# Node weights beside the scatter, and the flag read early, in a fused early-fusion network kernel on one core

## The chip, the cores and the metric

The kernel runs on one NeuronCore of a Trainium2 chip. The core has a matrix engine (PE, with its weight loads shown as PEld), a vector engine (DVE), an activation engine (ACT), GpSimd (POOL) and SyncE (SP, which here only issues DMAs). Each runs its own instruction stream; they meet in semaphores. The metric is device time of one execution in microseconds, median of several runs.

## What is computed

Four layers over a hidden state `h` of shape (2, 1152, 64), each with a token mixer and a feed-forward part, with layer norms between. The change touches the feed-forward part of layer 2: a graph attention network (GAT) routes tokens to 4 experts. Cut to that:

```python
h = (x_flat @ W_gat).reshape(M, HEADS, NUM_EXPERTS)      # M = 2304 nodes, 4 x 4
src = concatenate([edge_index[0], arange(M)])            # own edges are appended
dst = concatenate([edge_index[1], arange(M)])
e = leaky_relu((h*att_src).sum(-1)[src] + (h*att_dst).sum(-1)[dst], 0.2)
ee = exp(e - segment_max(e, dst)[dst])
denom = segment_sum(ee, dst)
agg = segment_sum(h[src] * (ee / (denom[dst] + 1e-16))[:, :, None], dst) + b_gat
scores = layernorm(agg, gamma, beta).mean(over heads)
top-2 of 4 experts -> softmax gates -> out = sum over experts of gate * mlp(x)
```

The edge list has 262144 random edges over 16384 node numbers, of which 2304 exist here. A number beyond the end is clamped on the gather side (so many edges have the last node as source) and dropped on the scatter side.

## The kernel before, in words

Tokens lie on the 128 partitions in 18 columns (`NT` = 18). The edges between existing nodes are few: they are picked from the list early in the kernel into 48 slots for each partition (`SLOTS`), handled in 24 groups of 2 (`GN` = 24). A node's own edge and the edges that come from the last node are not handled as edges: their contribution is one formula for all nodes, with the number of last-node edges of each node, `n_last`. That number is made by products of one-hots (`onehots` on DVE, `count` on PE) that run between the groups of the scatter.

`edge_pass(it)` exists on every engine. Its first half is the gather: PE spreads indices and gathers node rows (`spread`, `gather`), DVE masks and reduces them (`mask`, `select`), POOL folds. Then the edge terms are computed. The second half is the scatter: DVE and POOL make outer products (`spread_out`), ACT makes one-hots (`lo_onehots`), PE sums them in PSUM bank 7 (`scatter`), which later is read as `sums`. At its start DVE writes an integer `flag` (L1283): whether edges are left for which the 48 slots did not do.

After pass 0 each of PE, DVE and ACT loads the flag into a register and takes a branch over a loop with further passes: L1856-1862 on PE, L1362-1370 on DVE, L685-691 on ACT. With these inputs the loop is skipped. The body of the loop holds the code of a whole pass once more, with register indices.

The order of work is the written order of each engine's stream; there is no planner. Around the change it is:

- PE: last `scatter` and `count`; `join_counts` (L1844-1852, waits for `counts_used`, which DVE's copy of `pair_counts` gives); wait for the flag, read, branch; a matmul that spreads the last node's row over the partitions (L1863); wait for `node_shift_ready`; three steps `hidden(n)` of the experts' first layer (L1908); wait for `sums_read`; a fourth step; `gates_turn(1)`, which waits for the gates.
- DVE: copies of `pair_counts` (L1359) and `n_last` (L1361); read, branch; copy of `last_node` (L1375); weights of own and last-node edges (L1376-1382); wait for ACT's exponential; denominators (L1387-1393); numerators (L1403-1406); norm (`narrow_norm`, L818-825); two rounds of `pick` for the top 2 (L1196); gates (L1424-1444).
- ACT: last `lo_onehots`; read, branch; wait for `node_shift_ready`; exponential of the node weights (L693); three steps of Gelu on PE's hidden steps (`mlp4_step`, L695); square root for the norm (`root`, L697); an exponential for the gates (L700).

`link(x)` gives instruction x a semaphore and waits for it on the same engine, so the engine's stream does not go on before x is done.

Of the kernel before, what the change touches and what calls it, by code (L numbers as in the profile page):

```python
# [8 lines left out]
P = 128  # L9
# [82 lines left out]
def build(nc, xT, txt, gammaT, edges, weights, out):  # L92
    ctx = ExitStack()
    with ctx:
# [96 lines left out]
        def hold(engine, semaphore, value, alone=False):  # L191

            engine.wait_ge(semaphore, value)
            if alone:
                nc.vector.memset(held[:, sites[0]:sites[0] + 1], 0.0)
                sites[0] += 1
# [261 lines left out]
        def _(act):  # L458
# [223 lines left out]
                        lo_onehots(4 * r + u, u)  # L682

            edge_pass(0)
            act.wait_ge(flag_ready, 1)  # L685
            more = act.value_load(flag[0:1, 0:1], min_val=0, max_val=1)
            with act.If(more > 0):
                with act.Fori(1, PASSES) as it:
                    more = act.value_load(flag[0:1, bass.ds(it - 1, 1)], min_val=0, max_val=1)
                    with act.If(more > 0):  # L690
                        edge_pass(it)
            act.wait_ge(node_shift_ready, 1)
            nc.scalar.activation(node_w[:, 0, :, :, :], node_w[:, 1, :, :, :], ACT.Exp).then_inc(node_exp_ready, 1)  # L693

            for n in range(AHEAD):  # L695
                mlp4_step(n)
# [66 lines left out]
        def _(dve):  # L763
# [3 lines left out]
            def bc(ap, n):  # L767

                return ap.unsqueeze(ap.ndim).broadcast_to(list(ap.shape) + [n])
# [508 lines left out]
            def edge_pass(it):  # L1278
# [2 lines left out]
                hold(dve, rest_turned, it + 1, reg)  # L1281
                linked(it, V.tensor_reduce(small[0:1, 8:9], ps[0:1, 4, CH:CH + P], AX.X, ALU.max))
                V.tensor_scalar(flag[:, bass.ds(it, 1)], small[0:1, 8:9], 1.0, None, ALU.min).then_inc(flag_ready, 1)  # L1283

                def mask(g, u, first=False):

# [56 lines left out]
                def four_groups(r, first=False):  # L1343

                    for h in range(2):
                        for s in range(0 if reg else 1, 2):
                            spread_out(4 * r + (2 * h + s), 2 * h + s, first=first)
                        if not reg:
                            onehots(2 * r + (EARLY + h), h)

                four_groups(0, first=not reg)
                with dve.Fori(1, GN // 4) as r:
                    four_groups(r)
                hold(dve, scattered, it * GN + GN, reg)
                assert steps[0] == PASS_STEPS, steps

            edge_pass(0)
            dve.wait_ge(counted, COUNTS)
            V.tensor_copy(pair_counts[:, :], ps[:, 4, 0:2 * NHI]).then_inc(counts_used, 1)  # L1359
            dve.wait_ge(counts_joined, 1)  # L1360
            V.tensor_copy(n_last[:, :], ps[:, 4, CH:CH + NT]).then_inc(counts_used, 1)  # L1361
            dve.wait_ge(counts_used, 2)  # L1362
            more = dve.value_load(flag[0:1, 0:1], min_val=0, max_val=1)
            with dve.If(more > 0):
                with dve.Fori(1, PASSES) as it:
                    more = dve.value_load(flag[0:1, bass.ds(it - 1, 1)], min_val=0, max_val=1)
# [3 lines left out]
                        edge_pass(it)  # L1370


            own, far, top = node_w[:, 1, 0, :, :], node_w[:, 1, 1, :, :], node_w[:, 2, 0, :, :]
            dve.wait_ge(last_ready, 1)
            link(V.tensor_copy(last_node[:, :], ps[:, 5, 0:FEAT]))  # L1375
            link(V.tensor_tensor(own, table[:, 0:E2, :], dst_score, ALU.add))  # L1376
            link(V.tensor_tensor(far, dst_score, bc(last_node[:, 0:E2], NT), ALU.add))
            link(V.tensor_tensor(top, dst_score, bc(score_max[:, :], NT), ALU.add))
            for x in (own, far, top):
                link(V.scalar_tensor_tensor(x, x, 0.2, x, ALU.mult, ALU.max))  # L1380
            link(V.tensor_tensor(own, own, top, ALU.subtract))
            V.tensor_tensor(far, far, top, ALU.subtract).then_inc(node_shift_ready, 1)
            dve.wait_ge(node_exp_ready, 1)
            own, far = node_w[:, 0, 0, :, :], node_w[:, 0, 1, :, :]
            den, rden = node_w[:, 1, 0, :, :], node_w[:, 1, 1, :, :]
            dve.wait_ge(counts_used, 2)
            link(V.tensor_tensor(far, far, n_last[:, :].unsqueeze(1).broadcast_to([P, E2, NT]), ALU.mult))  # L1387
            sums = ps[:, 7, 0:FEAT * NT].rearrange("p (f t) -> p f t", t=NT)
            link(V.tensor_tensor(den, own, far, ALU.add))
            link(V.tensor_tensor(den, den, sums[:, 0:E2, :], ALU.add))  # L1390

            link(V.scalar_tensor_tensor(den, den, 1e-16, den, ALU.mult, ALU.add))
            link(V.reciprocal(rden, den))

            def four(x):
                return x.rearrange("p (h e) t -> p h e t", e=4)

            def per_head(x):
                return x.unsqueeze(2).broadcast_to([P, E2, 4, NT])

            a0 = T1[:, :, :, :].rearrange("p k b d -> p (k b d)")[:, 0:16 * NT].rearrange("p (f t) -> p f t", t=NT)
            a1 = T1[:, :, :, :].rearrange("p k b d -> p (k b d)")[:, 512:512 + 16 * NT].rearrange("p (f t) -> p f t", t=NT)
            link(V.tensor_tensor(four(a0), four(table[:, E2:FEAT, :]), per_head(own), ALU.mult))  # L1403
            link(V.tensor_tensor(four(a1), four(bc(last_node[:, E2:FEAT], NT)), per_head(far), ALU.mult))
            link(V.tensor_tensor(a0, a0, a1, ALU.add))
            V.tensor_tensor(a0, a0, sums[:, E2:FEAT, :], ALU.add).then_inc(sums_read, 1)
            dve.wait_ge(sums_read, 1)
            link(V.tensor_tensor(four(a0), four(a0), per_head(rden), ALU.mult))
# [120 lines left out]
        def _(pe):  # L1529
# [255 lines left out]
            def edge_pass(it):  # L1785
# [14 lines left out]
                def gather(g, s, first=False):  # L1800
                    pe.wait_ge(oht_ready, it * GN + g + 1)
                    if not first:
                        pe.wait_ge(product_step, (it * GN + g) * 2 - 2)
                    for t in range(GRP):
                        for i, (a, b) in enumerate(((0, 16), (16, FEAT))):
                            for k in range(3):
                                last_mm = MM(ps[:, 2 * s + t, a * NT:b * NT], turned_oh[s][:, (i * GRP + t) * P:(i * GRP + t + 1) * P],  # L1807
                                             parts[:, k, a:b, :].rearrange("p f t -> p (f t)"), start=k == 0, stop=k == 2)
                    last_mm.then_inc(gathered, 1)
# [12 lines left out]
                spread(GN - 1, 1)  # L1822
                gather(GN - 2, 0)
                gather(GN - 1, 1)

                def scatter(g, u, half_g=None):
                    if fresh and u % 2 == 0:
# [9 lines left out]
                with pe.Fori(0, GN // 4) as r:  # L1837
                    for h in range(2):
                        for s in range(2):
                            scatter(4 * r + (2 * h + s), 2 * h + s, 2 * r + h)  # L1840
                        if fresh:
                            count(2 * r + (EARLY + h), h)

            def join_counts():  # L1844

# [5 lines left out]
                                     start=t == 0, stop=t == 1, skip_group_check=True)  # L1851
                last_mm.then_inc(counts_joined, 1)

            edge_pass(0)
            join_counts()
            pe.wait_ge(flag_ready, 1)  # L1856
            more = pe.value_load(flag[0:1, 0:1], min_val=0, max_val=1)
            with pe.If(more > 0):
                with pe.Fori(1, PASSES) as it:
                    more = pe.value_load(flag[0:1, bass.ds(it - 1, 1)], min_val=0, max_val=1)  # L1860
                    with pe.If(more > 0):
                        edge_pass(it)
            MM(ps[:, 5, 0:FEAT], ident[:, P - 1:P].broadcast_to([P, P]), table[:, 0:FEAT, NT - 1], start=True, stop=True).then_inc(last_ready, 1)  # L1863


            def hidden(n):
                c, j = n // E2, n % E2
                if n >= 2:
# [35 lines left out]
                    last = nc.tensor.transpose(ps[:, 2, j * P:(j + 1) * P], out_channels(c)[:, j * P:(j + 1) * P], ident)  # L1904
                last.then_inc(mlp_out[3], 1)

            pe.wait_ge(node_shift_ready, 1)
            for n in range(AHEAD):  # L1908
                hidden(n)
            pe.wait_ge(sums_read, 1)  # L1910
# [248 lines left out]
```

## Time and profile before

| | |
|---|---|
| median of 3 runs | 631.1 us (630.46 to 632.36) |
| profiled execution | 631.09 us, of which span 629.3 us |
| mean granted TensorE clock | 0.78 |
| PE / PEld busy | 388.4 / 217.8 us (62% / 35% of the span) |
| DVE busy | 431.8 us (69%) |
| ACT busy | 262.0 us (42%) |
| POOL busy | 79.4 us (13%) |
| DMA, kind "instruction" | 31 packets, 0.38 MB |

Busy time is what an engine spends in its own instructions; reads of registers, branches and waits are not in it. The span is the profiled part of the execution. The table says that no engine is busy throughout; where the change acts, what counts is the chain of waits between 430 and 462 us.

### The profile page before, as it was taken

How to read it: one execution, taken by the hardware profiler on the slowest of the kernel's cores; microseconds unless marked ns; L12 is line 12 of the kernel's file. 1: busy time of each engine (PE TensorE's matmuls, PEld its weight loads, DVE VectorE, ACT ScalarE, POOL GpSimd, SP SyncE). 2: the span in 40 equal slices, each digit the busy share in tenths (PEclk: the TensorE clock that was granted, in tenths of full speed). 3: DMA queues.
4: the chain of work that ended last, by engine and by line, in shares of the span. 5: the costliest groups of instructions: out<-in, count | busy, mean ns of one | idle time of the engine just before them, and what ended most of it. 6: DMA issues, size and time to landing. Idle time of an engine off the chain costs nothing.

```text
span 629.3 us, 7210 instructions
## 1 busy us (share of the span) xinstructions
PE 388.4 (62%) x2295; PEld 217.8 (35%) x2296; DVE 431.8 (69%) x1075; ACT 262.0 (42%) x546; POOL 79.4 (13%) x54
## 2 busy tenths in 40 slices
PE   5995535838230034976044884897368678766997
PEld 2223335323020033424033663554122345544332
DVE  0888986997998965979975598996756455542000
ACT  2002224635832041643001785772445356732554
POOL 0000540310012000003000353552000000000000
PEclk9998655857756575997565798799669799966999
DMA  8900000000000000000000000000000000000001
GB/s 347 406 2 0 1 0 1 2 1 0 0 2 0 0 1 0 1 1 2 0 0 0 2 0 0 0 0 2 2 0 2 0 1 1 1 1 2 0 14 25
DMA packets 7343, 12.83 MB, mean 20 GB/s; under 512 B 4112, under 2 KB 4112, under 8 KB 6928
## 3 DMA queue, kind: packets, MB, share of 16 engines
q1 hardware_dynamic: 7312, 12.45, 5.2%
q8 instruction: 15, 0.25, 0.2%
q14 instruction: 16, 0.13, 0.1%
HBM read 11.84 MB, written 0.59 MB: 20 GB/s over the span
## 4 chain that ended last, share of the span: by engine, by line
PE 34%; DVE 21%; issue 9%; ACT 5%; POOL 3%; POOLq 0%; DVEq 0%; ACTq 0%
PE ps L1560 5%; PE ps L1833 4%; PE ps L1578 4%; DVE SA L1177 4%; POOL G L435 3%; DVE SA L1178 3%; PE ps L1538 2%; DVE SA L1180 2%; PE ps L1947 2%; PE ps L1744 2%; PE ps L1987 2%; PE ps L1735 1%; PE ps L1976 1%; DVE st L789 1%; PE ps L1896 1%
## 5 line engine op out<-in xcount | busy, mean ns | idle before, releaser
L511 ACT ACTIVATE G<-ps,weights_sb 128x384 f32<-128x384 f32 x96 | 50.3, 578 | 40.4 <-PE ps L1563 29.7
L1538 PE MATMUL ps<-weights_sb,X 128*128 128x128 f32 x63 | 15.2, 425 | 64.8 <-DVE X L809 64.8
L1560 PE MATMUL ps<-XF,weights_sb 64*128 64x384 f32 x192 | 47.3, 576 | 0.3 <-DVE st L1132 0.3
L1744 PE MATMUL ps<-weights_sb,SA 128*128 128x128 f32 x54 | 11.0, 356 | 55.3 <-DVE SA L1180 55.3
L479 ACT ACTIVATE T<-XC 128x384 f32<-128x384 f32 x27 | 14.0, 521 | 72.5 <-DVE XC L790 72.4
L1578 PE MATMUL ps<-G,weights_sb 128*64 128x384 f32 x192 | 42.5, 522 | 1.4 <-ACT G L511 1.4
L1833 PE MATMUL ps<-G 128*128 128x360 f32 x96 | 35.0, 508 | 10.8 <-POOL G L447 10.7
L1526 DVE TENSOR_TENSOR H<-ps,H 128x384 f32<-128x384 f32 x3 | 1.7, 558 | 49.7 <-PE ps L1585 49.7
L1538 PEld LDWEIGHTS ps<-weights_sb,X 128*128 128x128 f32 x63 | 12.5, 225 | 66.2 <-issue 43.3
L960 DVE TENSOR_TENSOR gam<-gam,digit_values 128x864 bf16<-128x864 bf16 (+1 forms) x30 | 32.8, 1137 | 0.0
L1807 PE MATMUL ps<-parts,ring 128*128 128x72 bf16 (+1 forms) x288 | 28.2, 251 | 4.4 <-ACT ring L651 4.0
L1744 PEld LDWEIGHTS ps<-weights_sb,SA 128*128 128x128 f32 x54 | 9.9, 267 | 56.5 <-DVE SA L1180 56.5
L1177 DVE SCALAR_TENSOR_TENSOR SA<-SA,powers 128x2 f32<-128x2 f32 (+14 forms) x44 | 24.8, 563 | 3.9 <-ACT SA L612 2.1
L1833 PEld LDWEIGHTS ps<-G 128*128 128x128 f32 x96 | 18.2, 202 | 20.8 <-ACT G L675 10.8
L997 DVE TENSOR_TENSOR ring<-ps,gam 128x512 f32<-128x512 f32 x32 | 20.6, 686 | 6.8 <-PE ps L1614 6.3
L1807 PEld LDWEIGHTS ps<-parts,ring 128*128 128x128 bf16 x288 | 21.0, 102 | 11.9 <-issue 4.0
L1560 PEld LDWEIGHTS ps<-XF,weights_sb 64*128 64x128 f32 x192 | 16.3, 204 | 25.2 <-ACT G L511 16.6
L447 POOL TENSOR_TENSOR G<-PR,PT 128x720 f32 (+1 forms) x12 | 21.4, 1784 | 20.8 <-PE ps L1833 14.5
L435 POOL TENSOR_TENSOR G<-G 128x360 f32<-128x360 f32 x24 | 21.0, 877 | 22.2 <-DVE G L1296 22.2
L1294 DVE TENSOR_TENSOR G<-ps,PT 128x576 f32<-128x576 f32 x24 | 18.1, 754 | 8.3 <-PE ps L1807 7.5
L647 ACT ACTIVATE ring<-ps,weights_sb 128x512 bf16<-128x512 f32 x24 | 16.4, 682 | 15.9 <-PE ps L1796 15.6
L1728 PE MATMUL ps<-weights_sb,Z 128*128 128x128 f32 x27 | 6.5, 427 | 22.1 <-DVEq L1444 11.6
(412 smaller groups left out, 977.6 us busy)
## 6 DMA issues: line engine op xcount, KB each, us to landing
gam<-gammaT SPq DMA_DIRECT2D x2, 2048.0 KB, 13.1
G<-edges SPq DMA_DIRECT2D x2, 1024.0 KB, 11.9
weights_sb<-weights SPq DMA_DIRECT2D x1, 1385.0 KB, 15.8
weights_sb<-weights SPq DMA_DIRECT2D x1, 955.5 KB, 13.2
weights_sb<-weights SPq DMA_DIRECT2D x1, 900.0 KB, 12.0
weights_sb<-weights SPq DMA_DIRECT2D x1, 867.0 KB, 12.2
out<-H SPq DMA_DIRECT2D x6, 96.0 KB, 1.8
XF<-xT SPq DMA_DIRECT2D x1, 512.0 KB, 4.2
```

The lines of the kernel that those rows point to most:

```text
L435: nc.gpsimd.tensor_tensor(product[u][:, :, :, 0:NT // 2], product[u][:, :, :, 0:NT // 2], product[u][:, :, :, NT // 2:NT], ALU.add).then_i ...
L447: nc.gpsimd.tensor_tensor(outer[u], e_w[:, at, :].unsqueeze(3).broadcast_to([P, GRP, FEAT, NT]), dst_hi_oh[:, at, :].unsqueeze(2).broadcas ...
L511: nc.scalar.activation(held_hidden(n, b), hidden_bank(n, b), func, bias=bias[:, j:j + 1]).then_inc(g_ready[m], 1)
L960: V.tensor_tensor(onehot, pairs[:, at, :].unsqueeze(2).broadcast_to(shape), digit_values[:, 0:width, :].unsqueeze(1).broadcast_to(shape), ...
L997: V.tensor_tensor(ring[:, u % 4, :], ps[:, u % 4, :], gam[:, j, th * 512:(th + 1) * 512], ALU.mult).then_inc(decay_ready, 1)
L1177: link(V.scalar_tensor_tensor(SA[:, :, dst], SA[:, :, src], p0, SA[:, :, dst], ALU.mult, ALU.add))
L1538: last = nc.tensor.transpose(ps[:, c, j * P:(j + 1) * P], blk(src, BC * c + j), ident)
L1560: last = MM(hidden_bank(n, b), w(w1, own[b])[:, j * P:(j + 1) * P], XF[own[b], at], start=True, stop=gate is None)
L1578: last = MM(ps[own[b], OUT_BANK[c], 0:CH], w(w2)[:, j * D:(j + 1) * D], held_hidden(n, b), start=j == 0 and not bias, stop=j == J - 1)
L1744: last = MM(ps[:, c, j * P:(j + 1) * P], x[:, at:at + P], m, start=i == 0, stop=i == len(pairs) - 1)
L1807: last_mm = MM(ps[:, 2 * s + t, a * NT:b * NT], turned_oh[s][:, (i * GRP + t) * P:(i * GRP + t + 1) * P], parts[:, k, a:b, :].rearrange("p ...
L1833: last_mm = MM(ps[:, 7, 0:FEAT * NT], dst_lo_oh[u][:, t, :], outer[u][:, t, :, :].rearrange("p f t -> p (f t)"), start=False, stop=False, ...
```

## The change

It does four things.

1. The last node's matmul on PE moves from behind the branch to ahead of the scatter of pass 0.
2. PE and DVE wait for the flag and load it into a register inside pass 0: PE ahead of the scatter, DVE right after it wrote it. The branch itself stays where it was. ACT's read stays at its branch.
3. The weights of own and last-node edges (up to the exponential's input) become a function `node_weights` that DVE runs after its last piece of the scatter, ahead of the wait for `scattered`. ACT's exponential goes ahead of its read and branch. What of denominators and numerators needs no `sums` goes ahead of DVE's branch.
4. PE's hidden steps wait for `counts_used` instead of `node_shift_ready`.

```diff
@@ ACT
             edge_pass(0)
+            act.wait_ge(node_shift_ready, 1)
+            nc.scalar.activation(node_w[:, 0, :, :, :], node_w[:, 1, :, :, :], ACT.Exp).then_inc(node_exp_ready, 1)
             act.wait_ge(flag_ready, 1)
             more = act.value_load(flag[0:1, 0:1], min_val=0, max_val=1)
             with act.If(more > 0):
...
-            act.wait_ge(node_shift_ready, 1)
-            nc.scalar.activation(node_w[:, 0, :, :, :], node_w[:, 1, :, :, :], ACT.Exp).then_inc(node_exp_ready, 1)
@@ DVE, edge_pass
                 V.tensor_scalar(flag[:, bass.ds(it, 1)], small[0:1, 8:9], 1.0, None, ALU.min).then_inc(flag_ready, 1)
+                first_more = None
+                if not reg:
+                    dve.wait_ge(flag_ready, 1)
+                    first_more = dve.value_load(flag[0:1, 0:1], min_val=0, max_val=1)
...
                 with dve.Fori(1, GN // 4) as r:
                     four_groups(r)
+                if not reg:
+                    node_weights()
                 hold(dve, scattered, it * GN + GN, reg)
                 assert steps[0] == PASS_STEPS, steps
+                return first_more
...
+            def node_weights():
+
+                own, far, top = node_w[:, 1, 0, :, :], node_w[:, 1, 1, :, :], node_w[:, 2, 0, :, :]
+                dve.wait_ge(last_ready, 1)
+                link(V.tensor_copy(last_node[:, :], ps[:, 5, 0:FEAT]))
+                link(V.tensor_tensor(own, table[:, 0:E2, :], dst_score, ALU.add))
+                link(V.tensor_tensor(far, dst_score, bc(last_node[:, 0:E2], NT), ALU.add))
+                link(V.tensor_tensor(top, dst_score, bc(score_max[:, :], NT), ALU.add))
+                for x in (own, far, top):
+                    link(V.scalar_tensor_tensor(x, x, 0.2, x, ALU.mult, ALU.max))
+                link(V.tensor_tensor(own, own, top, ALU.subtract))
+                V.tensor_tensor(far, far, top, ALU.subtract).then_inc(node_shift_ready, 1)
@@ DVE, after pass 0
             V.tensor_copy(n_last[:, :], ps[:, 4, CH:CH + NT]).then_inc(counts_used, 1)
+            own, far = node_w[:, 0, 0, :, :], node_w[:, 0, 1, :, :]
+            den, rden = node_w[:, 1, 0, :, :], node_w[:, 1, 1, :, :]
+            dve.wait_ge(node_exp_ready, 1)
+            link(V.tensor_tensor(four(a0), four(table[:, E2:FEAT, :]), per_head(own), ALU.mult))
             dve.wait_ge(counts_used, 2)
-            more = dve.value_load(flag[0:1, 0:1], min_val=0, max_val=1)
+            link(V.tensor_tensor(far, far, n_last[:, :].unsqueeze(1).broadcast_to([P, E2, NT]), ALU.mult))
+            link(V.tensor_tensor(den, own, far, ALU.add))
+            link(V.tensor_tensor(four(a1), four(bc(last_node[:, E2:FEAT], NT)), per_head(far), ALU.mult))
+            link(V.tensor_tensor(a0, a0, a1, ALU.add))
             with dve.If(more > 0):
...
@@ PE, edge_pass
                 gather(GN - 1, 1)
+                first_more = None
+                if fresh:
+                    MM(ps[:, 5, 0:FEAT], ident[:, P - 1:P].broadcast_to([P, P]), table[:, 0:FEAT, NT - 1], start=True, stop=True).then_inc(last_ready, 1)
+                    pe.wait_ge(flag_ready, 1)
+                    first_more = pe.value_load(flag[0:1, 0:1], min_val=0, max_val=1)
@@ PE, after pass 0
-            edge_pass(0)
+            more = edge_pass(0)
             join_counts()
-            pe.wait_ge(flag_ready, 1)
-            more = pe.value_load(flag[0:1, 0:1], min_val=0, max_val=1)
...
-            MM(ps[:, 5, 0:FEAT], ident[:, P - 1:P].broadcast_to([P, P]), table[:, 0:FEAT, NT - 1], start=True, stop=True).then_inc(last_ready, 1)
...
-            pe.wait_ge(node_shift_ready, 1)
+            pe.wait_ge(counts_used, 2)
             for n in range(AHEAD):
                 hidden(n)
```

The same operations go away behind DVE's branch (L1373-1389 and L1403-1405).

## Rows read from the trace of the kernel before

**Rows 1.** The page, part 4: shares of the chain that ended last, by engine.

```profile
PE 34%; DVE 21%; issue 9%; ACT 5%; POOL 3%; POOLq 0%; DVEq 0%; ACTq 0%
```

**Rows 2.** The chain in order of time, 436 to 462: start us, us, what.

```profile
437.06 0.43 PE ps L1849 x8
437.50 4.28 issue
```

**Rows 3.** Timeline 430 to 462: start, us, engine, line, operation [idle before <- releaser].

```profile
432.98 1.46 DVE L960 TENSOR_TENSOR gam<-gam,digit_values 128x864 bf16<-128x864 bf16 x2
...
436.78 0.23 DVE L1359 COPY pair_counts<-ps 128x72 f32<-128x72 f32 x1 [2.33 <-PE ps L1716]
...
437.55 0.18 DVE L1361 COPY n_last<-ps 128x18 f32<-128x18 f32 x1 [0.54 <-PE ps L1849]
...
442.23 0.18 DVE L1375 COPY last_node<-ps 128x20 f32<-128x20 f32 x1 [4.50 <-PE ps L1863]
...
444.31 0.23 DVE L1382 TENSOR_TENSOR PR<-PR 128x72 f32<-128x72 f32 x1
...
444.60 5.11 PE L1871 MATMUL ps<-XF,weights_sb 64*128 64x384 f32 x16 [2.41 <-DVE PR L1382]
...
444.93 0.23 DVE L1387 TENSOR_TENSOR PR<-PR,n_last 128x72 f32<-128x72 f32 x1 [0.39 <-ACT PR L693]
...
445.47 0.23 DVE L1390 TENSOR_TENSOR PR<-PR,ps 128x72 f32<-128x72 f32 x1
...
446.64 0.46 DVE L1403 TENSOR_TENSOR T<-table,PR 128x288 f32<-128x288 f32 x1
...
448.61 0.46 DVE L1408 TENSOR_TENSOR T<-T,PR 128x288 f32<-128x288 f32 x1
...
451.25 0.45 DVE L823 TENSOR_REDUCE st<-T 128x18 f32<-128x288 f32 x1
```

**Rows 4.** Timeline of ACT, 427 to 452.

```profile
429.06 0.42 ACT L675 ACTIVATE G<-ring 128x256 f32<-128x256 bf16 x1 [0.33 <-PE ps L1833]
444.58 0.32 ACT L693 ACTIVATE PR<-PR 128x144 f32<-128x144 f32 x1 [15.10 <-DVE PR L1382]
...
446.30 1.05 ACT L521 ACTIVATE G<-ps,weights_sb 128x384 f32<-128x384 f32 x2
...
450.14 1.28 ACT L493 ACT_TABLE_LOAD   x1
451.74 0.31 ACT L493 ACTIVATE st<-st,eps 128x18 f32<-128x18 f32 x1 [0.32 <-DVE st L823]
```

**Rows 5.** Timeline 461 to 470, PE's first transposes of the gates.

```profile
461.32 2.18 PE L1728 MATMUL ps<-weights_sb,Z 128*128 128x128 f32 x9 [11.61 <-DVEq L1444]
```

**Rows 6.** DMA, 437.5 to 441.7: GB/s in 40 slices; queues: packets, MB, share.

```profile
GB/s 0 0 0 0 0 0 0 0 0 0 0 0 0 156 0 0 0 0 0 0 0 78 0 0 0 0 0 0 0 0 0 0 0 0 0 0 0 0 0 0
...
q8 instruction: 1, 0.02, 2.1%
q14 instruction: 1, 0.01, 0.8%
```

**Rows 7.** DMA, 429.4 to 435.

```profile
GB/s 0 0 0 0 0 0 0 0 0 0 0 0 59 0 0 0 0 0 0 0 0 0 0 0 0 0 0 0 0 0 0 0 0 0 0 0 0 0 0 0
...
q14 instruction: 1, 0.01, 0.6%
```

**Rows 8.** Timelines of PE (383 to 397) and DVE (343 to 392).

```profile
395.61 2.16 PE L1833 MATMUL ps<-G 128*128 128x360 f32 x3 [10.70 <-POOL G L447]
...
350.94 0.76 DVE L1294 TENSOR_TENSOR G<-ps,PT 128x576 f32<-128x576 f32 x1 [5.14 <-PE ps L1807]
```

**Rows 9.** Busy by window: us, PE, PEld, DVE, ACT, POOL, granted clock, DMA, GB/s.

```profile
445.00:449.00 4.00, 4.00 (x14) 1.55 (x14) 3.69 (x10) 3.31 (x5) 0.00 (x0) 0.52 0.00 0
```

**Rows 10.** DMA, 441.7 to 444.1.

```profile
GB/s 0 0 0 0 0 0 0 0 0 0 0 0 273 137 0 0 0 0 0 0 0 0 0 0 0 0 0 0 0 0 0 0 0 0 0 0 0 0 0 0
...
q8 instruction: 1, 0.02, 2.9%
```

More of the change, by code:

```diff
@@ L1353, in edge_pass, with four, per_head @@
                     four_groups(r)
+                if not reg:
+                    node_weights()
                 hold(dve, scattered, it * GN + GN, reg)
                 assert steps[0] == PASS_STEPS, steps
-            edge_pass(0)
+                return first_more
+            a0 = T1[:, :, :, :].rearrange("p k b d -> p (k b d)")[:, 0:16 * NT].rearrange("p (f t) -> p f t", t=NT)
+            a1 = T1[:, :, :, :].rearrange("p k b d -> p (k b d)")[:, 512:512 + 16 * NT].rearrange("p (f t) -> p f t", t=NT)
+            def four(x):
+                return x.rearrange("p (h e) t -> p h e t", e=4)
+            def per_head(x):
+                return x.unsqueeze(2).broadcast_to([P, E2, 4, NT])
+            def node_weights():
[10 more added lines that the diff above has]
+            more = edge_pass(0)
             dve.wait_ge(counted, COUNTS)
@@ L1370, in _ @@
                         edge_pass(it)
[L1373 to L1387, printed above, removed]
             sums = ps[:, 7, 0:FEAT * NT].rearrange("p (f t) -> p f t", t=NT)
-            link(V.tensor_tensor(den, own, far, ALU.add))
             link(V.tensor_tensor(den, den, sums[:, 0:E2, :], ALU.add))
@@ L1393, in _ @@
             link(V.reciprocal(rden, den))
[L1395 to L1405, printed above, removed]
             V.tensor_tensor(a0, a0, sums[:, E2:FEAT, :], ALU.add).then_inc(sums_read, 1)
@@ L1842, in edge_pass @@
                             count(2 * r + (EARLY + h), h)
+                return first_more
             def join_counts():
@@ L1852, in join_counts @@
                 last_mm.then_inc(counts_joined, 1)
-            edge_pass(0)
+            more = edge_pass(0)
             join_counts()
-            pe.wait_ge(flag_ready, 1)
-            more = pe.value_load(flag[0:1, 0:1], min_val=0, max_val=1)
             with pe.If(more > 0):
```

## The prediction

> **What bounds the kernel now.** I read the page first, for the chain that ended last: its shares are spread over PE, DVE and ACT, and 9% of the span is "issue", time in which an engine waited for nothing that the profile shows [rows 1]. No engine is the bound of the whole; the kernel is a row of stages, and what this change is worth is read between the last scatter and the gates. There the chain has one long "issue" piece: 4.28 us from 437.50, right after the eight matmuls of `join_counts` [rows 2]. That is where PE reads the flag (L1857), branches over the further passes (L1858), and then issues the small matmul of the last node (L1863). The timeline shows what stands behind it: DVE copied `n_last` at 437.55 and did nothing for 4.50 us, until the copy of `last_node` at 442.23, which waits for that matmul; the nine operations of node weights follow back to back from 442.23 to 444.54, then ACT's exponential, then DVE's weights, sums, norm and top-2 up to the gates [rows 3, 4]. PE takes up the gates' transposes at 461.32 the moment DVE is done [rows 5], so a microsecond won on DVE before that is a microsecond of the kernel.
>
> What is the 4.28 us? The DMA view of the same stretch has two packets of kind "instruction", 16 KB on one queue and 8 KB on another, starting at 437.5 + 13.5 slices x 0.105 = 438.9 and 437.5 + 21 x 0.105 = 439.7 [rows 6]. Their shares give how long they took: 2.1% of 16 x 4.2 us is 1.41 us, 0.8% is 0.54 us. ACT took the same branch earlier: its last one-hot ended at 429.48 [rows 4], and an 8 KB packet follows at 429.4 + 12 x 0.14 = 431.1 [rows 7]. So each engine that takes the branch fetches code, and waits: PE 1.43 us to the packet, 1.41 in it, and 1.44 more until its matmul. The register read is somewhere in the first 1.43 us; it is not the bulk.
>
> [...]
>
> **The change part by part.** All times are of the profiled execution (629.3 us of span, 631.09 us in all; the median of the runs is 631.1, so the two can be used as one).
>
> 1. The last node's matmul goes ahead of the scatter, as do PE's wait for the flag and its read. PE is idle for 10.70 us there, before 395.61 [rows 8]. Cost 0: the matmul with its hand-over (442.23 - 441.78 = 0.45 us [rows 2, 3]) and a read that is under 1.43 us (4.28 us if all of the stall were the read) fit in it. Were the cover gone, both would be paid in full.
>
> 2. DVE reads its flag right after writing it, ahead of the first `mask`. It is idle for 5.14 us there, until the first gather is done at 350.94 [rows 8]. The read is between 0 and 4.5 us (all of DVE's idle at 437.7); I take 0.3, as it is inside the 1.43 us ahead of PE's packet together with the issue of the transfer. Hidden at either end; were there no cover, 0.3.
>
> 3. `node_weights` runs after DVE's last one-hots, which end at 434.44, and its queue then holds the wait for `scattered`. Nine operations take 444.54 - 442.23 = 2.31 us [rows 3]. They end at 436.80; DVE was idle for 2.33 us before the copy at 436.78 [rows 3]. So they fit almost to the tick: `pair_counts` is later by 0.05 us. Nothing else is queued there: the onehots and outer products that PE needs are all issued before. They are off the path now: 2.31 us saved, and the 0.45 us of matmul and hand-over before them.
>
> 4. ACT's exponential starts at about 436.84 and takes 0.32 us: done at 437.16, before DVE asks for it. The 0.39 us of that wait are gone.
>
> 5. DVE goes on from `n_last` (437.59 + 0.18, 0.04 late): `own` x table 0.49, `far` 0.27, `den` 0.27, `a1` 0.49, `a0 + a1` 0.49 (444.93 to 445.47 for two narrow ones, 446.64 to 448.61 for four wide ones [rows 3]). 437.79 + 2.01 = 439.80. Before, the same five stood behind the branch; their time is only moved ahead of it, but they don't hide the fetch: the branch comes after them in program order.
>
> 6. DVE's branch. Before, from 437.73: packet at 439.7 (1.98), 0.54 in it, and if the rest is like PE's 1.44, resumption at 441.7; that is 3.96 us, of which the read was part. Bounds: not under 2.5 - 1.4 = 1.1 (packet landed, read taken out at its most), not over 4.50 (DVE went on at 442.23). I take 3.9, near the nearest row: it goes on at 443.70.
>
> 7. After it: `den + sums`, the 1e-16 step, reciprocal: 446.64 - 445.47 = 1.17; `a0 + sums` 0.49; then the product of L1408, which started at 448.61 before and now starts at 443.70 + 1.66 = 445.36. Gain on DVE: 3.25 us. The variance (L823), 451.70 before, ends at 448.45.
>
> 8. ACT is the new question, because its own read and branch stood under 15.10 us of idle [rows 4] and now stand behind the exponential, its read not moved at all. Its stall: 1.60 to the packet, 0.6% of 16 x 5.6 = 0.54 in it [rows 7], and 1.44 (PE's) to 1.98 after (DVE's at the most, 442.23 less 440.25): 3.6 to 4.1. From 437.16 it goes on at 441.3 at the latest, loads the Gelu table (1.28) until 442.5. PE goes on at 437.54 + 4.28 - 0.3 = 441.5; it now waits for `counts_used`, given at 437.8. Its first hidden step was used by ACT 446.30 - 444.60 = 1.70 after PE began it, at the lower clock (0.52 granted [rows 9]; the idle before is as long now, so I keep it): 443.2. The three Gelu steps took 450.14 - 446.30 = 3.84: 447.05. Table of the square root 1.28: 448.35. The variance comes at 448.45. So ACT stays just ahead of DVE, by 0.1 us where it had 0.28 (451.42 against 451.70), and caps the gain at about 3.35 us. From the square root on the chain is the same work.
>
> Sum: 3.25, less 0.05 to 0.1 for what ACT's thin slack may cost: 3.1 us. 631.09 - 3.1 = **628.0 us**, or -0.5%. Range of this case: DVE's stall at 4.50 gives 2.65 us; at under 3.8 ACT's cap gives 3.35, or 4.0 if the read was as much as 1.4 us, as PE and so the Gelu steps come earlier by it. With half a microsecond for how the clock falls after the shift: 626.9 to 628.9.
>
> [...]
>
> **Rivals.** (a) The read is the stall, and the code packets only run beside it. For: a branch alone has no row here. Against: packets on both queues within 2 us of the branches, and none between 429.4 and 435 but ACT's own [rows 7]. DVE would then pass its branch at about 440.0 and the variance would end at 444.8; ACT would be last, with its read of 4.28 still behind the exponential: 437.16 + 4.28 + 1.28 + 3.2 to 3.83 + 1.28 = 447.2 to 447.8, where 451.74 was. Gain 3.9 to 4.5: 626.9 us.
>
> (b) A second fetch. At 441.7 + 12 x 0.06 = 442.4 the next blocks are fetched, right after both engines went on; the larger takes 2.9% of 16 x 2.4 = 1.11 us [rows 10]. PE then had 2.41 us of idle before its first hidden step [rows 3], which could hide such a wait; now the steps follow the branch at once. If its code, or ACT's, runs into the missing block, the packet's 1.1 us and PE's 1.44 us come on top, ACT's square root is 1.5 to 2.9 us later than in (8), and the gain is 0.3 to 1.8: about 630.2 us. For: the cover is gone. Against: DVE worked through its own second packet without a gap from 442.23 on.
>
> (c) Slower. The edits shift PE's and DVE's code by a few instructions ahead of the loops of the edge pass. Should the body of PE's scatter loop come to lie so that its back edge leaves what is held of the code, each of its 5 back edges pays a fetch, 2.8 us (packet to matmul) to 4.28: 14 to 21 us, less 3.1, about 645 us. It decides from the second missed back edge on. Against: in the profile no loop does that, and the shift is small against a block of 8 or 16 KB.
>
> **How the numbers follow.** My forecast 0.69, (a) 0.10, (b) 0.16, (c) 0.05. A measurement tells about 0.3% (1.9 us) from no change, so the line is at 629.2: the forecast and (a) are faster, 0.79; (b) is within, 0.16; (c) is slower, 0.05. The range from 626.4 to 630.0 holds the forecast, (a), and the milder half of (b).
>
> **What would show it.** In the profile after: nine small operations of DVE before `pair_counts`, which starts at 436.8 as before; the last node's matmul near 385. No 4.3 us of "issue" ahead of a 128x20 matmul, but DVE idle for about 3.9 us between `a0 + a1` and `den + sums`, with an 8 KB instruction packet in it: that is the step on which the sum rests. Idle of 0.3 us there would be (a). ACT: the exponential at 436.8, then some 4 us of nothing, the Gelu table, and a square root that starts at about 448.5, whichever of ACT and DVE is last. Gaps in PE's first hidden steps with a second packet beside them would be (b); idle time of PE at each round of the scatter, (c). If the gap on DVE is right and the end is not, the loss is behind the gates, where I take everything as shifted.

## The result, and the profile after

The changed kernel takes 627.55 us (median of 7 runs, 627.3 to 628.78) where the kernel before takes 631.1 (7 runs, 630.23 to 632.36). The ratio is 0.9941, 95% interval 0.9926 to 0.9955: 3.7 us or 0.6% faster. 628.0 had been forecast, from a gain of 3.1 us. The number is close, but the interval holds every gain from 2.8 to 4.7 us, so it can't vouch for the sum. Two terms of the sum were wrong, both by making the gain too small, and the profile shows which.

Timeline of the changed kernel, 431 to 462 us (start, duration, engine, line, operation, and in brackets the idle time before it with what ended it):

```profile
434.98 1.46 DVE L960 TENSOR_TENSOR gam<-gam,digit_values 128x864 bf16<-128x864 bf16 x2
...
436.36 0.17 DVE L1377 COPY last_node<-ps 128x20 f32<-128x20 f32 x1
...
438.13 0.55 PE L1724 MATMUL ps<-gam 128*128 128x72 bf16 x12
...
438.43 0.23 DVE L1384 TENSOR_TENSOR PR<-PR 128x72 f32<-128x72 f32 x1
438.70 0.32 ACT L686 ACTIVATE PR<-PR 128x144 f32<-128x144 f32 x1 [7.22 <-DVE PR L1384]
438.79 0.23 DVE L1388 COPY pair_counts<-ps 128x72 f32<-128x72 f32 x1
...
439.96 1.28 ACT L521 ACT_TABLE_LOAD   x1 [0.94 <-issue]
...
441.16 0.46 DVE L1399 TENSOR_TENSOR T<-T 128x288 f32<-128x288 f32 x1
...
443.05 4.79 PE L1880 MATMUL ps<-XF,weights_sb 64*128 64x384 f32 x16 [3.54 <-issue]
444.01 2.08 ACT L521 ACTIVATE G<-ps,weights_sb 128x384 f32<-128x384 f32 x4 [2.77 <-PE ps L1880]
444.52 0.23 DVE L1410 TENSOR_TENSOR PR<-PR,ps 128x72 f32<-128x72 f32 x1 [2.90 <-issue]
...
448.83 0.45 DVE L823 TENSOR_REDUCE st<-T 128x18 f32<-128x288 f32 x1
449.32 0.31 ACT L493 ACTIVATE st<-st,eps 128x18 f32<-128x18 f32 x1
...
458.89 2.18 PE L1736 MATMUL ps<-weights_sb,Z 128*128 128x128 f32 x9 [11.05 <-DVEq L1452]
```

The node weights now fill the idle time that stood before `pair_counts` [rows 3]; the exponential is done before DVE asks for it. What is left of the 4.28 us of "issue" [rows 2] is 2.90 us of DVE between `a0 + a1` (L1399) and `den + sums` (L1410), and beside it 3.54 us of PE before its hidden steps. ACT passed its own branch in 0.94 us, the read and the wait for the flag included: its Gelu table loads at 439.96.

The DMA view of 439.5 to 443.1 (slices of 0.09 us):

```profile
GB/s 0 0 0 0 0 0 0 0 0 0 0 91 182 0 0 0 0 0 0 0 0 0 0 0 0 0 0 0 0 0 0 0 0 0 0 91 0 0 0 0
...
q14 instruction: 2, 0.02, 1.7%
q8 instruction: 1, 0.02, 1.7%
```

An 8 KB and a 16 KB packet start near 440.6, and another of 8 KB near 442.7, 1.1 us after DVE's last operation. It takes half of 1.7% of 16 x 3.6, 0.49 us, and DVE goes on 1.3 us after it has landed. The 16 KB one is PE's: 1.1 us after its last matmul of `join_counts` (L1863, which ends at 439.51), 1.0 us long, and PE goes on 1.4 us after it. The 8 KB one near 440.6 is ACT's, by its place: it comes 1.5 us after the exponential, as the one at 431.1 in the kernel before came 1.6 us after the last one-hot. ACT's table load had begun at 439.96, 0.6 us earlier, so ACT did not wait for that packet.

To compare kernels I first take a measure that starts where the stretch starts: from the start of the copy of `pair_counts` to the root of the norm (L493), and to the gates' first transposes. Before: 451.74 - 436.78 = 14.96 and 461.32 - 436.78 = 24.54 us [rows 3 to 5]. After: 449.32 - 438.79 = 10.53 and 458.89 - 438.79 = 20.10. The stretch is shorter by 4.44 us. The spans of the two profiled executions, 629.3 and 627.0, differ by only 2.3, because in the profile of after this stretch began later. That was so long before the first edit. The `local_max` of DVE, in the kernel before and in the changed one (min/median/max ns, first and last start us):

```profile
L1267 DVE TENSOR_REDUCE local_max<-table x1: 228/228/228, 343.1 to 343.1; 128x4 f32<-128x72 f32 x1
```

```profile
L1267 DVE TENSOR_REDUCE local_max<-table x1: 228/228/228, 345.0 to 345.0; 128x4 f32<-128x72 f32 x1
```

So 1.95 us of drift (345.00 - 343.05, unrounded in the trace) were there where nothing differs, and single spans can't price an edit of this size.

The measure has a fault of its own: the moved node weights stand ahead of its mark, so they can delay the copy of `pair_counts` unseen. What the copy waits for otherwise is PE's last `count`. In the kernel before that is

```profile
436.12 0.55 PE L1716 MATMUL ps<-gam 128*128 128x72 bf16 x12
```

It ends at 436.67, and the copy starts 0.11 us later; in the profile of after, 438.68 and again 0.11. In four later profiles of kernels with the moved node weights it is 0.84 us. The table behind the experiments therefore counts from the end of this last `count` too, and from `local_max`, which lies ahead of all edits.

### The profile page after: what moved, and what is told of

It reads as the page before. It is cut to its first block, busy times and chain, and to the rows that moved or that the text cites. A ratio compares the mean times of both kernels' runs of the same rounds, so it can differ in the third digit from the quotient of the medians.

```text
span 627.0 us, 7210 instructions
## 1 busy us (share of the span) xinstructions
PE 389.7 (62%) x2295; PEld 219.7 (35%) x2296; DVE 431.6 (69%) x1075; ACT 261.6 (42%) x546; POOL 79.1 (13%) x54
## 4 chain that ended last, share of the span: by engine, by line
PE 34%; DVE 21%; issue 8%; ACT 5%; POOL 3%; POOLq 0%; DVEq 0%; ACTq 0%
PE ps L1568 5%; PE ps L1846 4%; PE ps L1586 4%; DVE SA L1177 4%; DVE SA L1178 3%; POOL G L435 3%; PE ps L1546 2%; DVE SA L1180 2%; PE ps L1956 2%; PE ps L1752 2%; PE ps L1996 1%; PE ps L1743 1%; PE ps L1985 1%; DVE st L789 1%; PE ps L1905 1%
## 5 line engine op out<-in xcount | busy, mean ns | idle before, releaser
L1752 PE MATMUL ps<-weights_sb,SA 128*128 128x128 f32 x54 | 11.6, 370 | 56.1 <-DVE SA L1180 56.1
```

What stands on the lines that cost most here:

```text
L1752: last = MM(ps[:, c, j * P:(j + 1) * P], x[:, at:at + P], m, start=i == 0, stop=i == len(pairs) - 1)
```

## The experiments

The theory, formed from the two profiles: each far branch costs a fetch of code, of three parts: some time until the packet starts, the packet, and 1.4 us after it; and the register read, which had been put at 0.3 us, is near 1 us. Rivals: the read or the branch is itself the stall; the shorter stall in the profile of after is luck of the packet's length. (Where a diff shows only DVE, PE has the same edit.)

**reads_only**: the kernel before, with the flag read early.

```diff
@@ edge_pass, after the flag is written (PE: ahead of the scatter)
+                if not reg:
+                    dve.wait_ge(flag_ready, 1)
+                    first_more = dve.value_load(flag[0:1, 0:1], min_val=0, max_val=1)
@@ after pass 0
-            more = dve.value_load(flag[0:1, 0:1], min_val=0, max_val=1)
```

> The kernel before, with nothing changed but that PE and DVE load the flag early, where the change loads it (branch, last node's matmul and node weights stay where they were). Theory 'fetch' (a taken branch over the further passes costs a code fetch, about 1.0 us until the packet, the packet, and 1.45 us after it; the read itself is 0.4 us on PE and 1.0 us on DVE): PE's idle before the last node's matmul falls from 4.28 to about 3.7 us (packet length varies by 0.4), DVE still waits for that matmul, so its idle falls from 4.50 to about 4.0, and the kernel gains 0.4 to 0.7 us. Theory 'read' (the stall is the register read): PE's idle falls under 1 us, and the kernel gains 3.5 us or more.

Measured: ratio 0.9992 (0.9976 to 1.0008); 14.00 us to the root. Its timeline, 430 to 456:

```profile
436.08 0.23 DVE L1364 COPY pair_counts<-ps 128x72 f32<-128x72 f32 x1 [1.41 <-PE ps L1720]
...
439.92 0.62 PE L1870 MATMUL ps<-table,weights_sb 128*128 128x20 f32 x2 [3.12 <-issue]
440.58 0.18 DVE L1379 COPY last_node<-ps 128x20 f32<-128x20 f32 x1 [3.55 <-PE ps L1870]
...
450.08 0.31 ACT L493 ACTIVATE st<-st,eps 128x18 f32<-128x18 f32 x1 [0.28 <-DVE st L823]
```

3.12 us of PE's 4.28 stay without a read behind them: the read is not the stall. The stretch gains 0.96 us, more than expected, and this is too little to be told from nothing in the times. PE's packet starts at 437.36, 0.56 us after the last matmul of `join_counts`, where it was 1.43 in the kernel before: the 0.87 us between them are the read, and all of it lay ahead of the packet.

**reads_and_matmul**: the same, and the last node's matmul ahead of the scatter.

```diff
@@ PE, edge_pass, ahead of the scatter
+                if fresh:
+                    MM(ps[:, 5, 0:FEAT], ident[:, P - 1:P].broadcast_to([P, P]), table[:, 0:FEAT, NT - 1], start=True, stop=True).then_inc(last_ready, 1)
@@ PE, after the branch
-            MM(ps[:, 5, 0:FEAT], ident[:, P - 1:P].broadcast_to([P, P]), table[:, 0:FEAT, NT - 1], start=True, stop=True).then_inc(last_ready, 1)
```

> The kernel before, with the early loads of the flag on PE and DVE and the last node's matmul ahead of the scatter; the node weights stay behind the branch. Theory 'fetch': DVE no longer waits for PE behind its branch, so between the copy of n_last and that of last_node it is idle for its own fetch alone, 2.9 us instead of 4.50: from pair_counts to the square root of the norm 14.96 - 1.6 = 13.4 us, a gain of 1.6 us; the other 2.8 of the whole 4.4 are then the node weights. Theory 'read': idle under 0.5 us, gain near 4.

Measured: ratio 0.9995 (0.9981 to 1.0009); 453.11 - 439.66 = 13.45 us to the root, as expected (13.4). Its timeline:

```profile
439.66 0.23 DVE L1364 COPY pair_counts<-ps 128x72 f32<-128x72 f32 x1 [2.34 <-PE ps L1720]
...
443.60 0.18 DVE L1379 COPY last_node<-ps 128x20 f32<-128x20 f32 x1 [2.99 <-issue]
```

DVE no longer waits for PE behind its branch: what it pays is its own fetch, 2.99 us. In the stretch these two edits are worth 1.5 us, and the moved node weights the other 2.9. In the times nothing of the 1.5 us shows: their interval, from 1.2 us faster to 0.6 slower, does not even hold it. Part of the answer lies behind the stretch: from the gates' first transposes to the end of the span the profiles differ by up to 1.8 us, 168.0 before, 169.0 here and in reads_only, 167.2 in late_reads. What sets that is not shown.

**late_reads**: the changed kernel, with the reads back at the branch.

```diff
@@ edge_pass
-                    dve.wait_ge(flag_ready, 1)
-                    first_more = dve.value_load(flag[0:1, 0:1], min_val=0, max_val=1)
@@ after pass 0, ahead of the branch
+            more = dve.value_load(flag[0:1, 0:1], min_val=0, max_val=1)
```

> The changed kernel, but PE and DVE load the flag right at the branch, as before the change. Theory 'the read costs 1.0 us on DVE': DVE's idle between a0 + a1 and den + sums grows from 2.90 to about 3.9 us, and PE's before its first hidden step from 3.54 to 3.9; the kernel is 1.0 us slower than the changed one (pair_counts to square root 11.5 instead of 10.53). Rival 'the read is 0.2 to 0.3 us and the rest was a shorter packet': 3.2 us and 10.8.

Measured: ratio 0.9945 (0.9925 to 0.9966); 11.51 us to the root. Its timeline:

```profile
442.55 4.94 PE L1880 MATMUL ps<-XF,weights_sb 64*128 64x384 f32 x16 [4.36 <-issue]
...
444.10 0.23 DVE L1410 TENSOR_TENSOR PR<-PR,ps 128x72 f32<-128x72 f32 x1 [3.80 <-issue]
```

The read costs DVE 3.80 - 2.90 = 0.90 us and PE 4.36 - 3.54 = 0.82. The packets bear it out: they start 2.0 us after the last operation on both engines, where it was 1.1 in the changed kernel, so the difference is not one of packet length. It was sized at 0.3 in the prediction. ACT's table is ready 0.1 us after the variance here, so of the 0.98 us that the stretch is longer 0.9 are the read. The time itself, 628.21 us, can't tell 1 us apart.

**near**: the changed kernel with the body of the further passes left out on PE and DVE.

```diff
                     more = dve.value_load(flag[0:1, bass.ds(it - 1, 1)], min_val=0, max_val=1)
-                    with dve.If(more > 0):
-                        take_edges(it)
-                        edge_fields(it)
-                        edge_pass(it)
+                    hold(dve, flag_ready, it, True)
```

> The changed kernel with the body of the further passes left out on PE and DVE (the loop over them holds only a read of the flag and a wait), so that the same branch, on the same register, is taken over a handful of instructions. The further passes don't run with these inputs. Theory 'fetch': DVE's idle at the branch falls from 2.90 to under 0.4 us, PE's from 3.54 to under 0.5, no instruction packet starts in those stretches; the end moves until ACT's chain binds: exponential, Gelu table, three Gelu steps, root table, some 8.5 us from pair_counts to the square root instead of 10.53: about 2 to 2.6 us faster than the changed kernel. Rival 'the branch itself costs it': idle stays at 2.9 and 3.5.

Measured: 625.1 us, ratio 0.9887 (0.9855 to 0.9919); 447.46 - 439.58 = 7.88 us to the root. Its timeline:

```profile
440.59 1.56 PE L1876 MATMUL ps<-XF,weights_sb 64*128 64x384 f32 x8 [0.29 <-DVE n_last L1390]
...
442.06 3.12 ACT L521 ACTIVATE G<-ps,weights_sb 128x384 f32<-128x384 f32 x6
442.66 0.23 DVE L1407 TENSOR_TENSOR PR<-PR,ps 128x72 f32<-128x72 f32 x1 [0.24 <-DVE T L1399]
```

The same branch on the same register, over a short body, costs 0.24 us on DVE and no visible time on PE, which waits 0.29 for `n_last`. The stall goes with the length of the code that is branched over. With it gone the stretch is 2.65 us shorter, and DVE is still last (the root waits 0.98 us for it); ACT's chain did not bind.

**hinted** and **hinted_turned**: the changed kernel with a prefetch hint for the far branch, marked behind the early read. The second turns the condition round; the first has `more > 0`, further passes first.

```diff
+        def far_if(engine, more, where, name, body):
+
+            engine.br_cond(more == 0, name + "_past", name + "_further").branch_hint(where)
+            with nc.body(name + "_further", valid_engines=[engine.engine]):
+                body()
+                engine.br(name + "_past")
+            nc.switch_bb(name + "_past")
@@ edge_pass
-                    first_more = dve.value_load(flag[0:1, 0:1], min_val=0, max_val=1)
+                    first_more = (dve.value_load(flag[0:1, 0:1], min_val=0, max_val=1), dve.mark_branch_hint_location())
@@ after pass 0
-            with dve.If(more > 0):
+            def further():
...
+            far_if(dve, more, where, "dve", further)
```

> The changed kernel with a prefetch hint for the branch on PE and DVE, right behind the early load of the flag; the branch is written as 'greater than 0 goes to the further passes, else past them'. If the stall is the fetch of the code behind the branch, and the hint names that code, the fetch runs beside the scatter: DVE's idle at the branch falls from 2.90 to under 0.5 us and PE's from 3.54 to under 0.6, as with the short body (0.24 and 0.29), and the kernel gains about 2.6 us on the changed one, some 625 us. If the hint names the further passes instead, or does nothing, the two stay at 2.9 and 3.5. [...]

> [...] Fetch theory: 0.3 us of idle on DVE and PE, a gain of 2.6 us on the changed kernel. If only this one of the two has it, the hint follows the first target as written; if neither has it, the hint is dropped or comes too early.

Measured: 625.09 us, ratio 0.9884 (0.9867 to 0.9901), and 624.87 us, ratio 0.9869 (0.9855 to 0.9883). To the root 8.30 and 8.31 us, to the transposes 17.86 and 17.88. Timeline of the first, 434 to 458:

```profile
437.22 0.23 DVE L1396 COPY pair_counts<-ps 128x72 f32<-128x72 f32 x1
...
438.22 1.56 PE L1891 MATMUL ps<-XF,weights_sb 64*128 64x384 f32 x8 [0.29 <-DVE n_last L1398]
...
440.74 0.23 DVE L1419 TENSOR_TENSOR PR<-PR,ps 128x72 f32<-128x72 f32 x1 [0.69 <-DVE T L1407]
...
445.52 0.31 ACT L501 ACTIVATE st<-st,eps 128x18 f32<-128x18 f32 x1 [1.21 <-DVE st L831]
```

And its DMA view, 384 to 390 (slices of 0.15) and 430 to 437 (of 0.175):

```profile
GB/s 0 0 0 0 0 0 0 0 0 0 0 0 0 0 0 0 109 0 0 0 0 0 0 0 0 0 0 0 0 0 0 0 0 0 0 0 0 0 0 0
...
q8 instruction: 1, 0.02, 1.0%
```

```profile
GB/s 0 0 0 0 0 0 0 0 0 0 0 0 47 0 0 0 0 0 0 0 0 0 0 0 0 0 0 0 0 0 0 0 0 0 0 0 0 0 0 0
...
q14 instruction: 1, 0.01, 0.3%
```

The 16 KB packet starts at 386.4, in the 10.47 us for which PE stands idle ahead of the scatter (387.1 in hinted_turned), and the 8 KB one at 432.1; from 437.9 to 438.8, where PE passes its branch, no packet starts. PE's stall is gone, DVE's is 0.69 us instead of 2.90, more than the 0.5 expected. Which target is written first makes no difference: with the condition turned PE has 0.28 us and DVE 0.69. This kernel holds all the code of the changed one, further passes included (they don't run with these inputs), and it beats the changed kernel and the one before.

No run has the branch written by `far_if` without the hint, so that this form of the branch alone took the stall away is not ruled out by a run. Against it speak the early packets: each of the four profiles with a hint has a 16 KB packet at 386 to 399 (386.4, 387.1 and, in the two kernels below, 398.5 and 398.1), where none without it has one, and at 432 to 433 one 8 KB packet more than the same kernel without the hint. That is all that the runs show of what a hint does: a packet ahead of the branch, and PE's idle there 0.29 us instead of 3.54. The trace doesn't show which code a packet holds, so which of the two targets a hint names is not shown. Why DVE's packet comes more than 80 us after the place that was marked is open.

**changed_again**: the changed kernel a second time.

> The changed kernel once more, for a second profile and more rounds on the same chip as the hinted ones. From pair_counts to the root of the norm 10.5 us as in the first profile, give or take 0.4 for the length of PE's packet; pair_counts itself may start anywhere between 436 and 440, as the stages before it differ by that much from profile to profile. Ratio to the kernel before 0.993 to 0.9945.

Measured: 628.09 us, ratio 0.9925 (0.9913 to 0.9938). To the root 448.68 - 437.58 = 11.10 us, not 10.53 as in the first profile, and more than the 0.4 allowed; the ratio too is just below the 0.993 expected. Its timeline:

```profile
436.18 0.55 PE L1724 MATMUL ps<-gam 128*128 128x72 bf16 x12
...
437.43 0.23 DVE L1384 TENSOR_TENSOR PR<-PR 128x72 f32<-128x72 f32 x1
437.58 0.23 DVE L1388 COPY pair_counts<-ps 128x72 f32<-128x72 f32 x1
...
441.82 5.32 PE L1880 MATMUL ps<-XF,weights_sb 64*128 64x384 f32 x16 [3.52 <-issue]
...
443.31 0.23 DVE L1410 TENSOR_TENSOR PR<-PR,ps 128x72 f32<-128x72 f32 x1 [2.90 <-issue]
443.52 1.05 ACT L521 ACTIVATE G<-ps,weights_sb 128x384 f32<-128x384 f32 x2 [3.28 <-PE ps L1880]
...
447.39 1.28 ACT L493 ACT_TABLE_LOAD   x1
447.62 0.45 DVE L823 TENSOR_REDUCE st<-T 128x18 f32<-128x288 f32 x1
448.68 0.31 ACT L493 ACTIVATE st<-st,eps 128x18 f32<-128x18 f32 x1
```

DVE's idle is the same 2.90. But here the variance is ready at 448.07 and the root's table only at 448.67: ACT is last, by 0.6 us. Busy time by window shows why (us, PE, PEld, DVE, ACT, POOL, granted clock, DMA share, GB/s), first in this run, then in the first profile:

```profile
441.80:445.00 3.20, 3.18 (x10) 1.57 (x12) 1.56 (x5) 1.26 (x3) 0.00 (x0) 0.50 0.03 8
```

```profile
443.00:444.00 1.00, 0.95 (x6) 0.69 (x8) 0.00 (x0) 0.00 (x0) 0.00 (x0) 1.00 0.06 16
444.00:445.00 1.00, 1.00 (x4) 0.00 (x0) 0.45 (x2) 0.98 (x2) 0.00 (x0) 0.54 0.00 0
```

At a granted clock of 0.50 the first Gelu follows PE's first hidden step by 1.70 us. In the first profile the granted clock was still 1.00 when PE took up its steps and fell to 0.50 a microsecond later, at 444.1, and the Gelu follows by 0.96. Here it had fallen from 1.00 to 0.50 at 439.7, while PE stood idle from 438.3 on.

The rows show a second loss, and the measure from `pair_counts` hides it. PE's last `count` ends at 436.73, but the copy starts at 437.58, when DVE is through with the node weights. In this profile PE finished the scatter 0.93 us earlier behind DVE's one-hots than in the kernel before: without the node weights there would have been 1.41 us of idle, as in reads_only, and not 2.33, and 2.31 us of node weights don't fit into that. Compared with the first profile they cost 0.84 - 0.11 = 0.73 us of the path. From the last `count` to the root it is 11.95 us here and 10.64 there. The same kernel shows both lengths; why PE finishes earlier in some profiles is not shown.

**hint_alone** and **hinted_again**: the kernel before with early reads and the hint and nothing moved, and the hinted kernel beside it.

> The kernel before with the early loads of the flag and the prefetch hint on PE and DVE, and nothing moved: the last node's matmul and the node weights stay behind the branch. If the fetch was the stall, PE's idle before the last node's matmul falls from 4.28 to under 0.7 us and DVE's before last_node from 4.50 to about 1.2 (0.5 of branch, the matmul's 0.45 and the hand-over). From pair_counts to the root of the norm 14.96 - 3.3 = 11.6 us, to the gates' transposes 21.2: a gain of 3.3 us, four fifths of the whole change's 4.2 without moving any work. The moves are then worth the rest down to the hinted kernel's 8.3: 3.3 us. If the hint only pays together with the moves, it stays above 13.

> The changed kernel with the hint (condition turned), on the same chip as the kernel with the hint alone: from pair_counts to the root 8.3 us and to the gates' transposes 17.9, and 0.986 to 0.989 of the kernel before; the kernel with the hint alone 0.993 to 0.996.

Measured: 627.6 us, ratio 0.9929 (0.9911 to 0.9947), and 624.79 us, ratio 0.9883 (0.9861 to 0.9904). With the hint alone:

```profile
437.40 0.23 DVE L1372 COPY pair_counts<-ps 128x72 f32<-128x72 f32 x1 [1.41 <-PE ps L1729]
...
438.13 0.40 PE L1881 MATMUL ps<-table,weights_sb 128*128 128x20 f32 x2
438.18 0.18 DVE L1374 COPY n_last<-ps 128x18 f32<-128x18 f32 x1 [0.54 <-PE ps L1867]
...
439.05 0.18 DVE L1388 COPY last_node<-ps 128x20 f32<-128x20 f32 x1 [0.69 <-PE ps L1881]
...
448.56 0.31 ACT L501 ACTIVATE st<-st,eps 128x18 f32<-128x18 f32 x1 [0.29 <-DVE st L831]
```

The last node's matmul is issued at once behind `join_counts`, and DVE stands idle for 0.69 us instead of 4.50. That is its own branch and not the matmul, since it is the 0.69 us of the hinted kernel again. 11.16 us to the root, against 11.6 expected (1.2 us of idle had been expected on DVE): a hint at the branch gives 3.8 us, about as much as all the moves of the change. Both together give 15.07 - 9.16 = 5.9 us from the last `count`. From `pair_counts` it would seem to be 6.6, but 0.73 of this went into its later start.

From three marks to the root of the norm, in us:

| kernel | from `pair_counts` | from PE's last `count` | from `local_max` | ratio of times |
|---|---|---|---|---|
| before | 14.96 | 15.07 | 108.7 | 1 |
| reads_only | 14.00 | 14.11 | 106.8 | 0.9992 |
| reads_and_matmul | 13.45 | 13.56 | 107.4 | 0.9995 |
| late_reads | 11.51 | 11.62 | 105.3 | 0.9945 |
| the change | 10.53 | 10.64 | 104.3 | 0.9941 |
| changed_again | 11.10 | 11.95 | 104.6 | 0.9925 |
| hint_alone | 11.16 | 11.27 | 104.0 | 0.9929 |
| hinted | 8.30 | 9.15 | 101.8 | 0.9884 |
| hinted_turned | 8.31 | 9.15 | 101.9 | 0.9869 |
| hinted_again | 8.32 | 9.16 | 101.9 | 0.9883 |
| near (passes left out) | 7.88 | 7.98 | 101.7 | 0.9887 |

In reads_only, changed_again, hint_alone and the three hinted kernels the last `count` ends 92.7 us after `local_max`, in the others 93.6 to 93.9; that is why the measure from `local_max` ranks some kernels otherwise than the one from the last `count`. From the root to the gates' first transposes it is 9.56 to 9.58 us everywhere: there the work is the same, as the prediction took it.

## Why the prediction came out right

By its own steps:

1. The last node's matmul and PE's read ahead of the scatter cost nothing: right. From `local_max` to PE's last `count` it is 93.6 us before and 93.7 after.
2. DVE's read under its 5.14 us of idle [rows 8]: right that it is hidden. Its size was wrong: 0.3 was taken, 0.9 is measured.
3. `node_weights` fits into the idle before `pair_counts`: right in this profile. It ends at 438.66, the copy starts at 438.79. Against the drift of 1.95 us, `pair_counts` is later by 2.01 - 1.95 = 0.06; 0.05 was forecast. But the 2.33 us of idle were taken from one profile as if they were fixed. Where they are 1.41, as in changed_again and the hinted kernels, it does not fit and costs 0.73 us.
4. The exponential off the path: right.
5. `a0 + a1` was to end 2.01 us behind the end of the copy of `n_last`; it ended 441.62 - 439.74 = 1.88 behind it. The first product overlapped the copy's end.
6. DVE's branch stalls for 3.9 us: wrong, 2.90. The form of the term was right (a fetch that remains when the read goes). But the sum kept 3.9 of the 3.96 us that it had worked out for DVE with the read in it, so it took off next to nothing for the read, not even the 0.3 of step 2; measured, the read is 0.90. It was thought that the issue of the fetch fills nearly all of the time ahead of the packet; in truth the read was about half of DVE's 1.98 us there. This one step made the gain on DVE 1.0 us too small.
7. 1.66 us from there to L1408, then as before: right (444.52 to 446.18 is 1.66).
8. ACT's branch stalls for 3.6 to 4.1 us and caps the gain at 3.35: wrong in its premise. The packet at 431.1 [rows 7] was read as a stall of ACT, but nothing of ACT showed one, as 15.10 us of idle lay over it. Once the exponential had moved, ACT was past its branch after 0.94 us, read included, and loaded its table while PE and DVE still stood; its own packet came 0.6 us after that load had begun. A code packet beside a branch shows that code is fetched, not that the engine waits for it. Why ACT had no need to wait, where PE and DVE had, is not shown. The cap was real in another form: it is PE's fetch and PE's clock that set ACT's Gelu steps, and in the second profile they did come last, by 0.6 us. The 1.70 us from hidden step to Gelu, taken over from a granted clock of 0.52 [rows 9], were right there (0.50) and 0.96 in the first profile (1.00 at its start).

From the last `count` the gain was thus 4.43 us in one profile and 3.12 in the other, where 3.1 had been summed; the times say 0.6% and, in the second set of rounds, 0.75%. The first profile is what the prediction's own sum gives with DVE's stall at 2.90 and no cap by ACT (3.25 + 1.0 + 0.13 from step 5 = 4.4). The 3.12 of the second is no proof of the sum: it is 4.43, less 0.57 because ACT came last and less 0.73 for node weights that did not fit, and neither loss was in the sum at these sizes. That 628.0 lies so near to 627.55 is in part luck; the mechanism, a fetch that stays at the branch while the rest moves off the path, was right. Rival (a), the read as the stall, falls with reads_only and near. Rival (b), a second fetch in the way of the hidden steps: further packets come after the branch in every profile (16 KB at 443.7 in the first of the changed kernel, at 442.4 in the second), and no timeline has another stretch of "issue" from there to the gates' transposes. Rival (c), a loop of the edge pass that runs out of code, was priced at 14 us or more; the 93.7 us from `local_max` to the last `count` show nothing of it, and from 380 to 428 us neither the kernel before nor the changed one has an instruction packet.

That the stall stays at the branch when the read is taken away carries the sum; ahead of the result it was the author's estimate from the packets at 438.9, 439.7 and 431.1, and reads_only shows it: 3.12 of PE's 4.28 us stay. The run near has 0.24 us on DVE over a short body against 2.90; from what length of code on a branch stalls no run here shows. The read of the flag measured 0.8 to 0.9 us, where 0.3 was in the sum.

Open: what exactly the 1.4 us between a packet's landing and the engine's next instruction are, and why the time ahead of PE's packet, with the read early, is 0.56 us in reads_only and 1.0 to 1.1 in the kernels where the last node's matmul has moved.

## What to carry to other kernels

A branch over code that is rarely run can cost a fetch of the code behind it: here 2.9 us on DVE and 3.5 on PE over a whole edge pass, but 0.24 us on DVE over a few instructions, and no wait for the packet at ACT's branch. Look for a stretch of "issue" with instruction packets in it, and try a prefetch hint marked ahead of the branch (here some 50 us on PE and over 80 on DVE) before moving work around it: here that alone gave 3.8 us, about as much as all the moves did. Price an edit of a few microseconds from a mark inside the profile that lies ahead of all that it moves, not from two spans, and look at idle time that is to be filled in more than one profile: 2.3 us in one were 1.4 in the next. What a stall hides under idle time is not known until the idle time is gone.

## What the runs showed of the hardware

- A taken branch over a whole edge pass, with the read early: 1.0 to 1.1 us to the packet (0.56 on PE in reads_only), 0.5 us (8 KB, DVE) or 0.9 to 1.1 us (16 KB, PE; 1.4 in the kernel before) in it, 1.3 to 1.5 us after it. The same branch over a short body: 0.24 us on DVE.
- ACT was past its branch, read included, after 0.94 us, before the packet that followed it had even started.
- With a hint, a 16 KB packet starts at 386.4 to 398.5, some 40 to 50 us ahead of PE's branch, where no kernel without one has any; PE stands idle for 0.29 us in the hinted kernel, and that for `n_last`; DVE still loses 0.69 us at the branch, 0.45 more than over the short body.
- Reading an integer of SBUF into a register costs 0.90 us on DVE and 0.82 on PE when it stands on the path, all of it ahead of the packet.
- The start of this stretch moves by 3.6 us between profiles of kernels that are the same up to the edge pass (436.08 to 439.66). 2.4 us of it are there at `local_max` already, and 1.2 come in the pass.
